# A delta-rule recurrence with experts: queries' sums in groups of four chunks instead of two, a ring of two groups instead of four, and new places for them in TensorE's and ScalarE's order

**Trace summary.** The page is one execution under the profiler, slowest core; times in us unless marked ns, Lnnn a source line. Parts: engine busy times, 40 slices in busy tenths (PEclk is TensorE's granted clock), DMA queues, the critical chain, the costliest instruction groups (busy, mean ns, idle before and its releaser), DMA issues.

```text
span 2868.6 us, 35550 instructions
## 1 busy us (share of the span) xinstructions
PE 2007.5 (70%) x11430; PEld 1346.8 (47%) x11430; DVE 2633.5 (92%) x4255; ACT 1058.3 (37%) x2669; POOL 1138.5 (40%) x1260
## 2 busy tenths in 40 slices
PE   2979999999930447789998999889931445314442
PEld 1434665456610445457765677557730344304442
DVE  7188898999989999999989899899969999999995
ACT  4545344544110003455545545455422332222320
POOL 5141012200008871511133111321169887898742
PEclk9989999999965678899999999999975677656776
DMA  7458422322213663233322422233143544334311
GB/s 179 138 170 283 155 78 74 97 91 78 74 42 96 193 209 112 69 99 107 114 78 89 156 83 71 89 104 135 53 100 78 144 98 91 70 81 96 79 35 46
DMA packets 287202, 303.47 MB, mean 106 GB/s; under 512 B 31860, under 2 KB 264088, under 8 KB 282792
## 3 DMA queue, kind: packets, MB, share of 16 engines
q1 hardware_dynamic: 262440, 267.56, 30.2%
q0 software_dynamic: 24576, 33.64, 5.7%
HBM read 170.87 MB, written 130.24 MB: 105 GB/s over the span
## 4 chain that ended last, share of the span: by engine, by line
PE 52%; DVE 25%; POOL 11%; issue 5%; ACT 3%; DMA 3%; SPq 1%; ACTq 0%; POOLq 0%; DVEq 0%
PE q_ps L643 11%; PE y_ps L729 9%; PE t_ps L582 9%; PE h_ps L582 8%; PE h_ps L702 7%; POOL xs_scratch L1106 4%; DVE work L1461 4%; DVE d_ps L1452 3%; DVE work L1447 3%; DVE prod_q L1481 3%; ACT xT L886 2%; PE t_ps L712 2%; PE h_ps L704 2%; POOL svar L1115 2%; PE x_ps L686 1%
## 5 line engine op out<-in xcount | busy, mean ns | idle before, releaser
L643 PE MATMUL q_ps<-prod_q,ident 128*128 128x128 f32 x4096 | 584.5, 311 | 413.6 <-DVE prod_q L1481 402.1
L643 PEld LDWEIGHTS q_ps<-prod_q,ident 128*128 128x128 f32 x4096 | 566.5, 224 | 442.9 <-DVE prod_q L1481 418.6
L1115 POOL TENSOR_SCALAR svar<-ssq 128x1 f32<-128x1 f32 x156 | 88.7, 568 | 760.2 <-ACT xhl L895 758.5
L1461 DVE TENSOR_TENSOR work<-work 128x512 f32<-128x512 f32 x512 | 381.7, 745 | 0.5
L1481 DVE TENSOR_TENSOR prod_q<-d_ps,qg 128x1024 f32<-128x1024 f32 x256 | 311.3, 1216 | 46.7 <-PE q_ps L643 46.7
L1447 DVE TENSOR_TENSOR work<-d_ps,wu 128x512 f32<-128x512 f32 x512 | 350.8, 685 | 0.3
L1452 DVE TENSOR_REDUCE d_ps<-work 128x32 f32<-128x512 f32 x512 | 350.0, 684 | 0.3
L1466 DVE TENSOR_REDUCE delta<-work 128x128 f32<-128x512 f32 x512 | 345.3, 674 | 0.3
L729 PE MATMUL y_ps<-wp,passing 128*128 128x256 f32 x1248 | 309.2, 391 | 0.6 <-ACT passing L912 0.6
L842 ACT ACTIVATE work<-q_ps 128x128 f32<-128x128 f32 x128 | 35.5, 277 | 707.5 <-PE q_ps L643 677.5
L1129 POOL DMA_INDIRECT row_flat<-ys_scratch,posi x128 | 241.9, 1889 | 55.1 <-DMA row_flat<-xn_scratch 18.2
(11 more groups left out here) (228 smaller groups left out, 3462.8 us busy)
## 6 DMA issues: line engine op xcount, KB each, us to landing
qkv_scratch<-passing SPq DMA_DIRECT2D x96, 256.0 KB, 2.5
kqv<-qkv_scratch SPq DMA_DIRECT2D x24, 1024.0 KB, 9.0
xs_scratch<-zeros SPq DMA_DIRECT2D x39, 514.0 KB, 4.3
xT<-xs_scratch SPq DMA_DIRECT2D x39, 514.0 KB, 5.0
wp<-w_scratch SPq DMA_DIRECT2D x39, 512.0 KB
wp<-in_w SPq DMA_DIRECT2D x39, 512.0 KB
ys_scratch<-row_flat SPq DMA_DIRECT2D x78, 256.0 KB, 2.5
row_flat<-xh_scratch SPq DMA_DIRECT2D x128, 128.0 KB, 2.7
```

The costliest lines, as they stand in the source:

```text
L643: last = nc.tensor.matmul(q_ps[:, 0:QG * DH * CH].rearrange("p (k x) -> p k x", k=QG), ident[:, :], src[:, :, i, :], start=i == 0, stop=i ...
L1461: at_o[h] = step(V.tensor_tensor(po[h], kg[:, n, :, :].rearrange("p (o i) c -> p o i c", o=1).broadcast_to(JIC), bc_mid(uj[:, n, h * HJ:(h ...
```

**Starting point.**

| | before |
|---|---|
| median of 3 runs | 2852.01 us (2846.75 to 2855.87) |
| profiled execution | 2870.31 us, span 2868.6 us |
| granted TensorE clock, mean | 0.853 |
| VectorE busy | 2633.5 us (92%) |
| TensorE matmul busy | 2007.5 us (70%) |
| ScalarE busy | 1058.3 us (37%) |
| GpSimd busy | 1138.5 us (40%) |
| chain that ended last | TensorE 52%, VectorE 25%, GpSimd 11% |

**Computes.**

```python
def step(S, inp):
    qt, kt, vt, at, bt = inp
    v_hat = jnp.einsum('bij,bi->bj', S, kt)
    err = vt - v_hat
    S = at[:, None, None] * S + bt[:, None, None] * (kt[:, :, None] * err[:, None, :])
    o = jnp.einsum('bij,bi->bj', S, qt)
    return (S, o)
...
s = attention(xn)                 # projections, causal convolutions, the scan above, RMS norm, gate, Wo
g = silu(experts(xn))             # top 2 of 8: w1, layer norm, gelu, w2, weights, layer norm
x = x + s * g
```

**Change tried.** The constant `QG`, chunks in a group, goes from 2 to 4, and `QRING`, groups in the ring, from 4 to 2, so the ring has the same size in SBUF. Each group is still summed by 16 matmuls, now with 256 columns instead of 128, and there are 64 groups instead of 128. The tables give new places for them; a number in them now counts groups of four chunks.

```diff
-QG = 2
+QG = 4
 NQ = NCH // QG
 POOL_TAPS = 3
-QRING = 4
+QRING = 2
 STEPS = 12
-Q_UNITS = {49: 1, 50: 2, 53: 3, 58: 4, 61: 5, 62: 6, 64: 7, 66: 8, 68: 9, 70: 10, 71: 11, 76: 12, 80: 13, 82: 14, 83: 15, 84: 16,
-     114: 17, 119: 18, 121: 19, 123: 20, 125: 21, 126: 22, 128: 23, 130: 24, 132: 25, 137: 26, 140: 27, 142: 28, 144: 29,
-     146: 30, 147: 31, 148: 32}
-Q_SCATTER = 44
-Q_HALVES = {0: 45, 1: 46, 2: 48, 14: 49, 15: 50, 16: 51, 17: 52, 18: 53, 19: 54, 20: 55, 21: 56, 22: 57, 23: 58, 24: 59, 25: 61, 26:
-     62, 27: 64, 40: 65, 41: 66, 42: 67, 43: 68, 44: 69, 45: 71, 46: 72, 47: 73, 48: 74, 49: 75, 50: 76, 51: 77, 52: 78, 53:
-     80, 65: 81, 66: 82, 67: 83, 68: 84, 69: 85, 70: 86, 71: 87, 72: 88, 73: 89, 74: 90, 75: 91, 76: 92, 77: 93}
-Q_LAST = {0: 96, 10: 97, 12: 98, 13: 99, 14: 100, 16: 101, 17: 102, 18: 103, 20: 104, 21: 105, 22: 106, 24: 107, 25: 108, 26: 109,
-     28: 110, 29: 111, 30: 112, 42: 113, 44: 114, 45: 115, 46: 116, 48: 117, 49: 118, 50: 119, 52: 120, 53: 121, 54: 122, 55:
-     128}
-Q_TILES = {1: 96, 13: 97, 15: 98, 16: 99, 17: 100, 19: 101, 20: 102, 21: 103, 23: 104, 24: 105, 25: 106, 27: 107, 28: 108, 29: 109,
-     31: 110, 32: 111, 33: 112, 45: 113, 47: 114, 48: 115, 49: 116, 51: 117, 52: 118, 53: 119, 55: 120, 56: 121, 57: 122, 58:
-     123, 60: 124, 61: 125, 62: 126, 64: 127, 65: 128}
-G_STORE5, G_HEADS7, G_STORE6 = 4, 11, 36
+Q_UNITS = {50: 1, 59: 2, 63: 3, 67: 4, 71: 5, 81: 6, 85: 7, 88: 8, 123: 9, 127: 10, 131: 11, 140: 12, 144: 13, 148: 14, 154: 15}
+Q_SCATTER = 22
+Q_HALVES = {2: 23, 3: 24, 15: 25, 17: 26, 19: 27, 21: 28, 23: 29, 25: 30, 27: 31, 28: 32, 40: 33, 42: 34, 44: 35, 46: 36, 48: 37,
+     49: 38, 51: 39, 53: 40, 65: 41, 67: 42, 68: 43, 70: 44, 72: 45, 74: 46, 76: 47}
+Q_LAST = {0: 48, 10: 49, 13: 50, 15: 51, 18: 52, 21: 53, 23: 54, 26: 55, 29: 56, 41: 57, 43: 58, 46: 59, 49: 60, 51: 61, 54: 62,
+     55: 64}
+Q_TILES = {1: 48, 13: 49, 16: 50, 18: 51, 21: 52, 24: 53, 26: 54, 29: 55, 32: 56, 44: 57, 46: 58, 49: 59, 52: 60, 54: 61, 57: 62,
+     59: 63, 62: 64}
+G_STORE5, G_HEADS7, G_STORE6 = 3, 10, 34
```

**Outcome.** Slower: a run takes 1.6% more time than it did.

| | before | after |
|---|---|---|
| median | 2853.0 us (2846.75 to 2855.87, 4 runs) | 2899.02 us (2893.45 to 2905.68, 4 runs) |
| ratio | | 1.0165, 95% interval 1.0138 to 1.0193 |
| profiled execution's span | 2868.6 us | 2903.9 us |
| VectorE busy | 2633.5 us | 2629.8 us |
| TensorE matmul busy | 2007.5 us | 1950.9 us |

The change made the kernel 46 us slower, 1.65%, although VectorE worked as long as before and TensorE 57 us less (45 of them behind the last expert half, where TensorE often waits). The spans differ by 35 us, less than the medians: the profiled execution of before was itself 17 us above its median, that of after 7.

What follows compares the result with a forecast made beforehand. Time was taken as set where VectorE's chain of chunks meets TensorE's fixed order: +22 us up to the gating, -5 at tile 5's end, +6 in the expert halves, giving 2875 us; range 2848 to 2897 in 8 cases of 10.

Steps and rivals of the forecast that it cites:

- the first mechanism: Up to the gating: tile 0's last sum moves to a later place in TensorE's order, gating some 22 us later.
- the term for the expert halves: Expert stage: halves with 7.7 us of sums alternate with halves waiting for normalisation; 5 to 10 us lost, +6 summed.
- the one for the ring: VectorE's waits for ring places: one group of slack gives about as much waiting as the 46.7 us of before.
- The sums' own cost: TensorE's sums hardly get cheaper: two small groups take 7.1 us, one large group 7.1 to 7.7.
- Tile 0 ends later: Convolution units: tile 0's last sum stands behind unit 88 instead of 84, so its end comes 22 to 25 us later.
- Tile 1 has no wait to give back: Tile 1, ahead of the gating: nothing absorbs tile 0's delay, so gating, dispatch and experts start some 22 us later.
- One large group instead of three small ones ahead of tile 5's end gives 5 us back: Expert stage, tile 5's end, set by TensorE: three sums become one of double size, about 5 us back.
- The last stage has no term of its own: Behind tile 5's end: the sum +22 - 5 + 6 holds no separate term for this stage.

Runs made afterwards that it cites:

- early units: Changed kernel with only the convolution units' table folded from the kernel before (group 8 behind unit 84, not 88): 2881.67 us, ratio 1.0068 to the kernel before.

**Why the prediction missed: right on slower, and half of the loss unseen.**

The forecast was 2875 us, 22 above the kernel before; it came out at 2899, 46 above, just over the end of the range (2897). The sum was +22 us up to the gating, -5 at tile 5's end and +6 in the expert halves. The traces have +23.1, -5.6 and +26.9. The direction and the first mechanism were right; the term for the expert halves was mis-sized, and the one for the ring was taken as nothing.

- **The sums' own cost: right.** Two small groups held TensorE for 2 x 3.57 us, one large one for 6.90, so merging gives TensorE only some 0.2 us for four chunks. The forecast had 7.1 to 7.7; the 7.7 is four times the 1.93 us that eight matmuls of 256 columns took in a row, and not from the row that it names, which has 391 ns for one.
- **Tile 0 ends later, since its last sum stands behind unit 88 instead of 84: right in kind.** The forecast was 22 to 25 us. The trace shows 12.6 (476.0 to 488.6), in an execution in which TensorE had come to tile 3's gate logits 7.9 us earlier than in the profile of before; taken from there it is 20.5, and 20.4 in a second run of the changed kernel.
- **Tile 1 has no wait to give back: right, but it gained waits.** The forecast said that VectorE would wait about as long as before for places in the ring, whose slack is smaller now. It waited 72.3 us instead of 46.7, and 9.6 of it fell into tile 1, on the way to the gating, with 1.3 at the tile's end. The gating began 23.1 us later. That this is so near the forecast 22 is luck: tile 0 gave 12.6 and not 22 to 25, and 10.9 us of waits that the sum had left out made up for it. Part of them has a cause that the forecast didn't have: from 490 to 570 us TensorE waited 9.44 us for rows from GpSimd, against 4.48 before, and ran 17.0 us at a granted clock of 0.50 (1.2 GHz) during and behind these waits, where before it kept 1.00. With only the table for the convolution units put back to the old places, and groups still of four, it began at 797.0 us and the ratio fell from 1.0165 to 1.0068.
- **The expert halves: the step that failed.** The forecast saw that large groups alternate with empty halves and put 5 to 10 us on it, 6 in the sum. The stretch from the end of expert half 0 to that of half 77 took 26.9 us longer (972.0 to 998.9). What it left out is that odd and even halves differ. Behind an even half TensorE waits 2.09 us for ScalarE's copy of rows if nothing else stands there. The forecast named another wait, for the normalisation; in the changed kernel's expert stage (1060 to 2090 us) TensorE waited 20.9 us for normalised rows and 71.0 us for copied ones. The small groups of before filled the wait behind an even half, and cost 5.13 us for four chunks in two halves. The changed table put 13 of 25 large groups behind odd halves, where each costs 6.96 us and fills nothing, against 4.85 us behind an even one. All sums in this stretch came to 148.7 us instead of 130.6, and some 13 of these 18 us are due to the places. About 5 are four more chunks that are now summed ahead of half 77's end; the forecast counted what this gives back behind half 77 and not what it costs here. The last 8.8 us are not explained (see below). The trace of before had both kinds of half (9.03 and 11.73 us without sums, 12.65 and 13.24 with a small group), but the forecast had not set them side by side. With 11 groups moved by a single half, from odd to even, the same stretch took 967.7 us and the ratio fell from 1.0165 to 1.0085.
- **One large group instead of three small ones ahead of tile 5's end gives 5 us back: right.** Half 77 to the end of tile 5's wait took 5.6 us less. The forecast's own terms give less, 3.0 to 3.6 (3 x 3.57 less 7.1 to 7.7).
- **The last stage has no term of its own: right.** It took 734.0 us against 738.9, and its length varies by more than that from kernel to kernel (the last section).

The main cause of the 46 us is thus the places of the sums in TensorE's order, of those among the convolution units (tile 0's last above all) and of those among the expert halves, and not the size of the groups by itself. With groups of four and a ring of two kept, and only these two tables changed (the units' sums at the old places, the halves' sums behind even halves), the kernel took 0.9973 times the kernel before (0.9956 to 0.9990), so the whole loss was gone; on the same chip it took 2854.81 us, the changed kernel 2907.09 and the kernel before 2865.0. With groups of two and a ring of four at the changed kernel's places it took 1.0280. The clock is not the cause either: its mean was 0.853 before and 0.837 in the changed kernel, but also 0.841 in the kernel that had lost nothing. The size matters through the places: the large groups at the exact old places still took 1.0138, with half 0 to half 77 at 996.2 us.

The Trainium skill says, in "TensorE: Matmul & The Clock Gate", section "Step-by-step: what each phase is for", that matmuls stay in program order and that only weight loads are pulled ahead. The traces agree: the rows' transposes that waited 2.09 us for ScalarE held up all matmuls behind them.

What stays open are the 8.8 us by which the expert stretch grew beyond the cost of its sums. They come mostly from the halves beside VectorE's preparation of tiles, which don't all go one way: the end of half 4 to that of half 12 took 5.6 us less than before in the changed kernel, half 29 to half 40 took 7.1 more (132.9 against 125.8) and half 54 to half 61 took 5.0 more. With the groups behind even halves the second was still 132.1, so that the parity of places isn't its cause, and the third was back at its old length. How these halves meet the preparation was not tried by itself. Open is also whether the later start of tile 3's gate logits belongs to the kernel before or to its one profiled execution.

**What to carry to other kernels.**

Filler work in an engine's fixed order is worth what it hides: list what a slot costs with and without it, for each kind of slot apart, since a mean over the slots (here 9.03 and 11.73 us) hides the one wait that can be filled. When pieces are merged, half of the slots go empty, so leave those empty that have no wait to fill, and don't take over the old places without a look at their kind. When work moves from one stretch to the next, count it in both. A sum that a serial chain waits for at its end must stand where its inputs are ready: with such sums moved forward by a few slots the gating began 24.4 us earlier and the kernel ended about 28 us earlier.

**What was not expected of the hardware.**

VectorE's largest product in the chain took longer in the last stage than elsewhere, and not equally long from kernel to kernel. From the groups by shape, tile 5's end to the end of the span, for the kernel before and for the one with early units:

```profile
L1461 DVE TENSOR_TENSOR work<-work 128x512 f32<-128x512 f32 x128 | 119.2, 931 | 0.1
L1447 DVE TENSOR_TENSOR work<-d_ps,wu 128x512 f32<-128x512 f32 x128 | 87.6, 685 | 0.1
```

```profile
L1456 DVE TENSOR_TENSOR work<-work 128x512 f32<-128x512 f32 x128 | 126.2, 986 | 0.1
L1442 DVE TENSOR_TENSOR work<-d_ps,wu 128x512 f32<-128x512 f32 x128 | 87.6, 684 | 0.1
```

The mean of this product over the whole span of before is 745 ns; in the last stage, where GpSimd is busiest, it was 931 and 986, while the product beside it that reads PSUM stayed at 685 and 684. The trace of before shows what the long ones have in common. The longest, with what GpSimd did beside it:

```profile
2282.35 4.00 DVE L1461 TENSOR_TENSOR work<-work 128x512 f32<-128x512 f32 x1
```

```profile
2281.77 1.58 POOL L1129 DMA_INDIRECT row_flat<-ys_scratch,posi  x1
2282.78 2.94 POOL L1148 TENSOR_TENSOR wp<-wp 128x1024 f32<-128x1024 f32 x1
2285.09 1.83 POOL L1154 TENSOR_TENSOR xhl<-xhl,xT 128x256 f32<-128x256 f32 x1
```

Of the 128 in the last stage, 83 overlap a TENSOR_TENSOR of GpSimd and took 1064 ns on average; the other 45 took 690 and none over 750. The same holds in all eight traces: over the whole span, none without such an overlap took over 752 ns. So the long ones occur only beside GpSimd's products; no run took these away to see it from the other side. The excess is 32 us in the last stage of before (83 x 0.38), where VectorE is busy 95% of the time, and it is not the same from kernel to kernel: over the eight profiled executions tile 5's end to tile 7's end lay between 688.2 and 703.1 us, and the two longest, 703.1 and 700.5, have the largest means, 986 and 962 ns, the shortest has the smallest, 855. I estimate from 128 x (986 - 855) ns that up to 17 us between two of these executions can come from this alone.
